# A language-model tower on one core: token numbers laid out by partition, opening transfers in one queue, three gathers and the last batch's slots issued earlier

## The chip, the cores and the metric

The kernel runs on one core of a Trainium2 chip. A core has a matrix engine (TensorE, PE), a vector engine (VectorE, DVE), a scalar engine (ScalarE, ACT), GpSimd (POOL), a sync engine that mostly issues transfers (SyncE, SP), and 16 DMA engines. Each engine runs its own instructions in program order and waits on semaphores. Results of matmuls land in PSUM; everything else lives in the on-chip memory SBUF. The metric is the device time of one execution in microseconds (us), as the median of several runs.

## The reference

The reference looks up 4,096 token numbers (8 batches of 512) in a table of 64 coordinates, projects them to 192 channels and normalises them, adds a linear attention with random features, and adds a mixture of experts that sends each token to one of 8 experts.

```
basin = basin_coords[token_ids]                       # (8, 512, 64)
h = rms_norm(basin @ proj_w.T) * norm_w               # (8, 512, 192)

x = layernorm(h)
q, k, v = split(x @ W_qkv)                            # 12 heads of 16
q1 = features(q), k1 = features(k)                    # exp(q @ proj_mat.T - |q|^2/2 - max) + eps, 44 features a head
out = (q1 @ (k1.T @ v)) / (q1 @ sum(k1))
h = h + out @ W_proj + b_proj

x = layernorm(h)
probs = softmax(x @ router_w); e = argmax(probs); p = max(probs)
h = h + p * (relu(x @ wi[e]) @ wo[e])                 # 192 -> 768 -> 192
```

The maximum in k1 is over all tokens of all batches, so no batch of queries can be finished before all keys were seen.

## The kernel before

Everything is in `lm_tower`, one block of straight code and short loops for each engine. A batch has 512 tokens, as 128 partitions by 4 (`TPB`): partition p holds tokens 4p to 4p+3 of each batch. The program has an opening and three phases.

**Opening.** SP loads the token numbers (L415, into `idx_i`, 128 partitions by 8 batches by 4) and the first part of the constants and small weights (L416, into `cst`); ACT's queue loads `wqkv` (L664). SP then waits for `wqkv` and loads the rest (L418 to L420). DVE turns the token numbers into table indices in four operations (L855 to L858, signal `idx_r`) and, when `cst` is there, makes the first projection weights `pw` (L861, L862). PE warms up with 12 matmuls of ones (L1318), waits for `pw` (L1324), and folds the weights into combined ones; its first use of `wqkv` is L1337.

**Keys, step_a.** For each batch POOL gathers the table rows of the 512 tokens in four indirect transfers of 128 rows (`gather`, L493). DVE splits them (L877, L878), PE transposes and multiplies, DVE reduces to two numbers per token (`stats`: `quad`, `qs`, `rms2`, then `pow_in` by the copy L896 and by L897), and POOL raises them to the power -1/2 (`power`, L501). A batch's scores need that power. POOL also sums and weighs the values (L525 to L532) that the state matmul L1407 reads. POOL's order at the start is: gathers of batches 0 and 1, the first gather of batch 2, the power of batch 0, three gathers of batch 2, two of batch 3; then `step_a(0)`: the power of batch 1, two gathers of batch 3, four of batch 4.

**Queries, step_b.** For each batch b, PE makes the features, the attention output in two halves (`attend`, L1552, signal `ek_r`), its transposes (`attn_t`, L1561) and the output projection (`project`, L1573). DVE normalises each half (`normalise`, L1127 and L1128), adds the residual (`row_sums`, L1138), takes row statistics (L1146, L1151) and routes (`route`: which expert; L1077 to L1094, signal `cnt_r`). `route_slot(b)` makes the scaled logits `dscl` (L1105) and the place of each token in its expert's list, from a prefix sum in PSUM that it reads with L1108 (signal `pref_used`; `project` of the next batch overwrites that bank and waits for it); `gate(b)` takes the softmax's sum from ACT's exponential (L784, `pexp`) and completes the row. POOL gives the row's scale and number (`row_tail`, L598, L599, signal `std_r`) and then scatters the rows to `slots` in device memory (`send`, L565). ACT, in its own order, does the exponential L784 of batch b-1 and then copies the transposes of batch b out of PSUM (L733), which `project` reads.

The last batch, b=7, differs: `first_table` (L1185 to L1202) makes a table of the first 7 expert tiles from the first 6 batches' counts. SP reads it (L442) and loads these tiles' rows from `slots` (L447). DVE loads expert weights for the first two (`first_weights`, L1169), and `normed(0)` (L1161) normalises the first rows when they have landed.

**Experts, step_c.** 39 tiles of 128 rows, in pairs: PE transposes the rows (L1651), computes the hidden layer (`hidden`, L1663 and L1668), applies the second weights (L1693). ACT copies transposes (L799) and applies relu (L823); DVE adds up (L1305); POOL scatters to the output (L636). The first two pairs interleave with the routing of batch 7: PE's prefix sums for batch 7 (`last_places`) come behind the second transposes, and ACT's relu of pair 0 comes behind the exponential of batch 7 (L817), which needs `dscl` of batch 7. In the routing of batch 7 DVE does `normed(1)` and the weights of pair 1 between routing steps, and `normed(2)` at the head of `route_slot(7)`.

## Time and profile before

| | |
|---|---|
| median of 3 runs | 460.24 us (458.68 to 460.33) |
| the profiled execution | 457.83 us, span 456.0 us |
| PE busy | 411.5 us (90%) |
| DVE, POOL, ACT busy | 240.5, 195.7, 189.1 us |
| chain that ended last | PE 71%, DVE 13%, POOL 5%, issue 4%, ACT 2%, DMA 2% |
| mean granted TensorE clock | 0.972 |

The profile is of one execution. Its span runs from the first to the last instruction; the 1.8 us by which the execution is longer lie around it. Busy time counts what an engine executes. In the timeline a row gives start, duration, engine, source line, operation, output and inputs, and in brackets how long the engine stood idle before it and what released it. The keys take from about 24 to 122 us, the queries until about 266 us, the experts the rest.

### The profile page before, as it was taken

To read this page: it belongs to the slowest core of one execution; us is meant where nothing else is said; L and a number is where in the kernel's file an instruction comes from. 1 tells how busy PE (TensorE), PEld (TensorE's weight loads), DVE (VectorE), ACT (ScalarE), POOL (GpSimd) and SP (SyncE) were. 2 spreads that over 40 slices of the span, in tenths; PEclk is the share of its full clock that TensorE was granted. 3 is DMA by queue.
4 is the path that set the end of the run, shared out by engine and by line. 5 is a ranking of instruction groups with operands and counts; after the bars stand their busy time and mean duration, and the time that the engine had idled before them with its cause. 6 is when DMAs were issued, how large, how long until landed. Compare 5 with 4: busy or idle time off the path is not lost.

```text
span 456.0 us, 10201 instructions
## 1 busy us (share of the span) xinstructions
PE 411.5 (90%) x3110; PEld 375.2 (82%) x3111; DVE 240.5 (53%) x814; ACT 189.1 (41%) x442; POOL 195.7 (43%) x228
## 2 busy tenths in 40 slices
PE   7977889997899999999998588999999999999970
PEld 6866667785798988989987588999999999999970
DVE  1258888886657786786687465332332242232110
ACT  3237666776545445346344115234224324323200
POOL 5347888564235457457547033221221222122130
PEclk9989999999999999999999788999999999999996
DMA  5329311000089801101101213211111121111000
GB/s 118 17 65 128 21 13 14 0 0 2 27 208 278 252 2 37 37 0 39 37 2 38 65 37 111 64 48 46 37 36 35 29 60 47 36 54 44 19 24 0
DMA packets 29889, 24.26 MB, mean 53 GB/s; under 512 B 4383, under 2 KB 27987, under 8 KB 29858
## 3 DMA queue, kind: packets, MB, share of 16 engines
q1 hardware_dynamic: 25218, 15.89, 13.1%
q0 software_dynamic: 4432, 7.55, 8.3%
q10 hardware_dynamic: 208, 0.44, 0.4%
q8 instruction: 15, 0.25, 0.2%
q14 instruction: 16, 0.13, 0.1%
HBM read 15.81 MB, written 8.74 MB: 54 GB/s over the span
## 4 chain that ended last, share of the span: by engine, by line
PE 71%; DVE 13%; POOL 5%; issue 4%; ACT 2%; DMA 2%; SPq 1%; DVEq 0%; POOLq 0%; ACTq 0%
PE psum L1693 17%; PE psum L1663 12%; PE psum L1668 7%; PE psum L1552 5%; PE psum L1573 5%; PE psum L1370 4%; PE psum L1371 3%; PE psum L1651 3%; POOL basin_all L493 2%; DVE rmax L989 2%; PE psum L1532 2%; PE psum L1534 2%; PE psum L1407 2%; PE psum L1533 2%; DVE cnt L1094 1%
## 5 line engine op out<-in xcount | busy, mean ns | idle before, releaser
L636 POOL DMA_INDIRECT out<-ev_flat,oidx x39 | 39.2, 1004 | 128.0 <-DVE ev_flat L1305 73.3
L1693 PE MATMUL psum<-w_all,s_flat 128*128 x468 | 79.3, 326 | 0.0
L1693 PEld LDWEIGHTS psum<-w_all,s_flat 128*128 128x128 f32 x468 | 75.6, 190 | 0.1
L823 ACT ACTIVATE s_flat<-psum 128x384 f32<-128x384 f32 x78 | 32.0, 496 | 99.0 <-PE psum L1668 99.0
L1305 DVE SCALAR_TENSOR_TENSOR ev_flat<-psum,ev_flat 128x192 f32<-128x192 f32 x39 | 16.3, 418 | 102.6 <-PE psum L1693 102.6
L1663 PE MATMUL psum<-ev_flat,wi_room 128*128 128x128 f32 x468 | 57.3, 280 | 3.4 <-ACT ev_flat L799 3.4
L1663 PEld LDWEIGHTS psum<-ev_flat,wi_room 128*128 128x128 f32 x468 | 56.4, 197 | 3.8 <-issue 3.8
L565 POOL DMA_INDIRECT slots<-row,slot x32 | 32.3, 1010 | 50.8 <-issue 33.6
L1552 PE MATMUL psum<-kv,features_sb 128*128 128x102 f32 (+1 forms) x320 | 39.5, 276 | 2.0 <-POOL features_sb L606 1.6
L1552 PEld LDWEIGHTS psum<-kv,features_sb 128*128 128x128 f32 x320 | 37.8, 192 | 3.4 <-issue 1.7
L493 POOL DMA_INDIRECT basin_all<-in_L_tok_basin_coords,idx x32 | 31.1, 973 | 12.5 <-issue 8.9
L1037 DVE TENSOR_REDUCE smax<-psum 128x6 f32<-128x264 f32 x64 | 26.3, 429 | 14.5 <-PE psum L1371 13.7
L1668 PE MATMUL psum<-ev_flat,wi_room 64*128 64x128 f32 x468 | 31.5, 281 | 0.0
L774 ACT ACTIVATE features_sb<-psum 128x512 f32<-128x512 f32 x40 | 23.9, 598 | 15.8 <-PE psum L1534 12.2
L1668 PEld LDWEIGHTS psum<-ev_flat,wi_room 64*128 64x128 f32 x468 | 27.7, 187 | 2.4
L1573 PE MATMUL psum<-wp,at 97*128 97x200 f32 (+1 forms) x128 | 26.9, 359 | 2.9 <-ACT at L733 2.9
L1169 DVE COPY wi_room<-w_all 128x768 f32 x39 | 21.9, 560 | 13.9 <-issue 12.8
L1370 PE MATMUL psum<-f_b_hi,xt 128*128 128x264 f32 (+1 forms) x96 | 27.8, 316 | 1.0 <-ACT xt L733 0.8
L1371 PE MATMUL psum<-f_b_lo,xt 128*128 128x264 f32 (+1 forms) x96 | 28.1, 303 | 0.0
L606 POOL TENSOR_SCALAR features_sb<-features_sb 128x1024 f32<-128x1024 f32 (+1 forms) x24 | 21.9, 913 | 13.3 <-ACT features_sb L774 8.6
L1573 PEld LDWEIGHTS psum<-wp,at 97*128 97x128 f32 (+1 forms) x128 | 23.7, 208 | 3.3 <-ACT at L733 3.3
L989 DVE TENSOR_REDUCE rmax<-psum 128x1 f32<-128x528 f32 x32 | 22.4, 701 | 3.0 <-PE psum L1371 2.8
(261 smaller groups left out, 818.0 us busy)
## 6 DMA issues: line engine op xcount, KB each, us to landing
w_all<-in_L_ffn_wo SPq DMA_DIRECT2D x8, 576.0 KB
ev_flat<-slots SPq DMA_DIRECT2D x39, 102.0 KB, 2.0
w_all<-in_L_ffn_wi SPq DMA_DIRECT2D x16, 192.0 KB, 6.2
w_all<-in_L_ffn_wi SPq DMA_DIRECT2D x16, 96.0 KB, 6.3
slots<-blank SPq DMA_DIRECT2D x8, 102.0 KB, 2.4
slots<-blank SPq DMA_DIRECT2D x1, 714.0 KB, 5.4
out<-ev_flat,oidx POOLq DMA_INDIRECT x39, 2.3
basin_all<-in_L_tok_basin_coords,idx POOLq DMA_INDIRECT x32, 3.6
```

The costliest lines, as they stand in the source:

```text
L493: g.indirect_dma_start(out=basin_all[:, b, j, :], out_offset=None, in_=coords, in_offset=bass.IndirectOffsetOnAxis(ap=idx[:, b, j:j + 1], ...
L565: g.indirect_dma_start(out=slots, out_offset=bass.IndirectOffsetOnAxis(ap=slot[u][:, j:j + 1], axis=0), in_=row[u][:, j, :], in_offset=Non ...
L636: g.indirect_dma_start(out=out_rows, out_offset=bass.IndirectOffsetOnAxis(ap=oidx[u][:, 0:1], axis=0), in_=orow[u], in_offset=None, bounds ...
L823: a.activation(hid[u % 2][k].rearrange("p (g r) n -> p r g n", r=2)[:, r], bank(hb[k][r], DF // 2).rearrange("p (g n) -> p g n", n=P), ACT ...
L989: link(v.tensor_reduce(rmax[u][:, j:j + 1], psum[:, q:q + 2, 0:HALF], AX.XY, ALU.max))
L1370: mm(dst, lhsT=lhsT, rhs=f_hi[name][:, c0:c1], start=True, stop=False)
L1371: return mm(dst, lhsT=lhsT, rhs=f_lo[name][:, c0:c1], start=False, stop=True)
L1552: ins = mm(where, lhsT=eq[:, i, j * P:(j + 1) * P], rhs=weights, start=jj == 0 and i == 0, stop=jj == 1 and i == CH - 1, skip_group_check= ...
L1573: ins = mm(psum[:, (7, 5)[pair], jj * EXT:(jj + 1) * EXT], lhsT=at[pair][0:rows, (jj * 2 + k) * P:(jj * 2 + k + 1) * P], rhs=wp[0:rows, k, ...
L1663: mm(psum[:, hb[k][f % 2], f // 2 * P:(f // 2 + 1) * P], lhsT=wi_now[u][k][:, f * P:(f + 1) * P], rhs=xe[k][:, f % 2, :], start=f < 2, sto ...
L1668: ins = mm(psum[:, hb[k][f % 2], f // 2 * P:(f // 2 + 1) * P], lhsT=wi_now[u][k][r, DF + f // 2 * P:DF + (f // 2 + 1) * P], rhs=xe[k][r, 1 ...
L1693: ins = mm(bank(yb[k], D), lhsT=hid[u % 2][k][:, f, :], rhs=wo_all[:, bass.ds(e, 1), f, :].rearrange("p e n -> p (e n)"), start=f == 0, st ...
```

## The change

Five things change. The token numbers are rearranged before they are handed to the kernel, so that a partition's 32 numbers lie in one run of 128 B; they were 8 runs of 16 B per partition. `wqkv` is loaded by SP, third in its queue, and no longer by ACT. The three remaining gathers of batch 2 stand ahead of the first power on POOL. `pow_in` is written by the addition itself, without the tile `rms2` and the copy L896. And in the last batch DVE's order is changed.

```
-            with nc.allow_non_contiguous_dma(reason="runs of 4 ids"):
-                sp.dma_start(idx_i[:], ids.rearrange("b (p j) -> p b j", j=TPB)).then_inc(ids_in, 16)
+            sp.dma_start(idx_i[:], ids.rearrange("p (b j) -> p b j", j=TPB)).then_inc(ids_in, 16)
             sp.dma_start(cst[:, 0:C_PACK], consts[:, 0:C_PACK]).then_inc(w_in, 16)
+            sp.dma_start(wqkv, w_qkv.rearrange("(k p) n -> p k n", p=KC)).then_inc(w_qkv_in, 16)
             sp.wait_ge(w_qkv_in, 16)
...
             gather(0)
             gather(1)
-            gather(2, (0,))
+            gather(2)
             pool.wait_ge(pool_const, 10)
             power(0)
-            gather(2, (1, 2, 3))
             gather(3, (0, 1))
...
-            act.dma_start(wqkv, w_qkv.rearrange("(k p) n -> p k n", p=KC)).then_inc(w_qkv_in, 16)
...
-                link(v.tensor_scalar(rms2[:], qs[:, :, 0], EPS_RMS, None, ALU.add))
-
-                v.tensor_copy(pow_in[:, 0:TPB], rms2[:])
-                v.scalar_tensor_tensor(out=pow_in[:, TPB:2 * TPB], in0=rms2[:], scalar=EPS_LN, in1=qs[:, :, 1],
+                link(v.tensor_scalar(pow_in[:, 0:TPB], qs[:, :, 0], EPS_RMS, None, ALU.add))
+                v.scalar_tensor_tensor(out=pow_in[:, TPB:2 * TPB], in0=pow_in[:, 0:TPB], scalar=EPS_LN, in1=qs[:, :, 1],
                                        op0=ALU.mult, op1=ALU.add).then_inc(pow_in_r, 1)
...
                 if isinstance(b, int) and b == NB - 1:
                     first_table()
+                    route_slot(b - 1, 1 - u)
+                    normalise(b, 0)
+                    gate(b - 1, 1 - u)
+                    normalise(b, 1)
                     first_weights()
-                    normalise(b, 0)
-                    normalise(b, 1)
                     normed(0, 0, 0)
-                    route_slot(b - 1, 1 - u)
-                    gate(b - 1, 1 - u)
```

On DVE, in the last batch, from the end of `first_table`: L1169 are the weight copies, L1127 and L1128 `normalise`, L1161 `normed(0)`, L1105 to L1115 `route_slot(6)`. Before:

```order
538 L1202 TENSOR_TENSOR step<-took 1x8
542 L1169 COPY wi_room<-w_all 128x768
546 L1169 COPY wi_room<-w_all 128x768
547 L1127 RECIPROCAL zr<-psum 128x24
548 L1128 TENSOR_TENSOR attn<-psum,zr 128x384
549 L1127 RECIPROCAL zr<-psum 128x24
550 L1128 TENSOR_TENSOR attn<-psum,zr 128x384
551 L1161 TENSOR_SCALAR ev_flat<-ev_flat 128x192 x2
552 L1105 TENSOR_TENSOR dscl<-dlog,row 128x32
558 L1115 TENSOR_TENSOR slot<-rank,sbase 128x4
559 L1120 TENSOR_REDUCE psm<-pexp 128x4
```

After, at the same place:

```order
532 L1202 TENSOR_TENSOR step<-took 1x8
533 L1105 TENSOR_TENSOR dscl<-dlog,row 128x32
539 L1115 TENSOR_TENSOR slot<-rank,sbase 128x4
540 L1127 RECIPROCAL zr<-psum 128x24
541 L1128 TENSOR_TENSOR attn<-psum,zr 128x384
542 L1120 TENSOR_REDUCE psm<-pexp 128x4
544 L1127 RECIPROCAL zr<-psum 128x24
545 L1128 TENSOR_TENSOR attn<-psum,zr 128x384
549 L1169 COPY wi_room<-w_all 128x768
553 L1169 COPY wi_room<-w_all 128x768
554 L1161 TENSOR_SCALAR ev_flat<-ev_flat 128x192 x2
```

`dscl` and the slots went from behind `normed(0)` to the head, the weight copies from the head to behind the second normalise.

On POOL, at the start of the keys, where L493 is a gather and L501 the power. Before:

```order
17 L493 DMA basin_all<-in_L_tok_basin_coords,idx 128x64 [waits idx_r]
18 L493 DMA basin_all<-in_L_tok_basin_coords,idx 128x64 x7
19 L493 DMA basin_all<-in_L_tok_basin_coords,idx 128x64 [waits gathered0]
21 L501 TENSOR_TENSOR scales<-pow_in,neg_half 128x8 [waits pow_in_r,pool_const]
22 L493 DMA basin_all<-in_L_tok_basin_coords,idx 128x64 x3
23 L493 DMA basin_all<-in_L_tok_basin_coords,idx 128x64 [waits gathered1]
```

After (the same lines are L497 and L505 there):

```order
17 L497 DMA basin_all<-in_L_tok_basin_coords,idx 128x64 [waits idx_r]
18 L497 DMA basin_all<-in_L_tok_basin_coords,idx 128x64 x7
19 L497 DMA basin_all<-in_L_tok_basin_coords,idx 128x64 [waits gathered0]
20 L497 DMA basin_all<-in_L_tok_basin_coords,idx 128x64 x3
22 L505 TENSOR_TENSOR scales<-pow_in,neg_half 128x8 [waits pow_in_r,pool_const]
23 L497 DMA basin_all<-in_L_tok_basin_coords,idx 128x64 [waits gathered1]
```

Three gathers went from behind the power to ahead of it; no wait was added.

## Rows read from the trace of the kernel before

**Rows 1.** Timeline of the opening: start us, us, engine, line, op, tiles [idle before].
```profile
0.71 0.46 SPq L415 DMA_DIRECT2D idx_i<-in_x  x1
...
1.08 2.93 PE L1318 MATMUL psum<-ones 128*128 128x128 f32 x12 [1.08 <-POOL inv_d L475]
...
1.23 0.61 SPq L416 DMA_DIRECT2D cst<-in_consts  x1
...
5.01 0.18 DVE L855 TENSOR_SCALAR idx_f<-idx_i 128x32 f32<-128x32 int32 x1 [4.89 <-DMA idx_i<-in_x]
...
5.63 0.16 DVE L861 COPY pw<-cst 96x16 f32<-96x16 f32 x1
...
6.17 0.91 PE L1324 MATMUL psum<-pw,inv_d 96*96 96x72 f32 x4 [2.17 <-DVE pw L862]
...
9.36 1.91 PE L1337 MATMUL psum<-gt,wqkv 96*96 96x128 f32 x8
```

**Rows 2.** Transfers by line: count, KB each, median us from issue to landing.
```profile
ev_flat<-slots SPq DMA_DIRECT2D x39, 102.0 KB, 2.0
...
wqkv<-in_L_attn_W_qkv ACTq DMA_DIRECT2D x1, 432.0 KB, 4.0
...
cst<-in_consts SPq DMA_DIRECT2D x1, 155.5 KB, 4.1
```

**Rows 3.** Timeline of DVE in the last batch.
```profile
251.66 0.15 DVE L1202 TENSOR_TENSOR step<-took 1x8 f32<-1x8 f32 x1
...
253.72 0.56 DVE L1169 COPY wi_room<-w_all 128x768 f32 x1 [0.24 <-issue]
...
255.34 0.56 DVE L1128 TENSOR_TENSOR attn<-psum,zr 128x384 f32<-128x384 f32 x1
...
258.62 0.38 DVE L1161 TENSOR_SCALAR ev_flat<-ev_flat 128x192 f32<-128x192 f32 x1 [0.30 <-DMA ev_flat<-slots]
...
258.91 0.18 DVE L1105 TENSOR_TENSOR dscl<-dlog,row 128x32 f32<-128x32 f32 x1
...
259.99 0.18 DVE L1121 RECIPROCAL row<-psm 128x4 f32<-128x4 f32 x1
...
263.05 0.76 DVE L1138 SCALAR_TENSOR_TENSOR row<-h,ratio,psum 128x200 f32<-128x200 f32 x2 [2.87 <-PE psum L1573]
...
265.63 0.76 DVE L1138 SCALAR_TENSOR_TENSOR row<-h,ratio,psum 128x200 f32<-128x200 f32 x2 [0.91 <-PE psum L1573]
...
270.55 0.57 DVE L1094 TENSOR_TENSOR cnt<-cnt,onehot 128x8 f32<-128x8 f32 x3
...
272.33 0.67 DVE L1161 TENSOR_SCALAR ev_flat<-ev_flat 128x192 f32<-128x192 f32 x2 [1.20 <-PE psum L1651]
```

**Rows 4.** Timeline of PE and ACT there.
```profile
259.13 0.23 ACT L784 ACTIVATE pexp<-dscl 128x32 f32<-128x32 f32 x1 [11.52 <-DVE dscl L1105]
...
259.90 5.70 PE L1573 MATMUL psum<-wp,at 96*128 96x200 f32 x16 [2.85 <-ACT at L733]
...
267.17 2.92 PE L1663 MATMUL psum<-ev_flat,wi_room 128*128 128x128 f32 x24 [0.78 <-ACT ev_flat L799]
...
275.62 4.54 PE L1663 MATMUL psum<-ev_flat,wi_room 128*128 128x128 f32 x24 [2.61 <-ACT ev_flat L799]
```

**Rows 5.** Window: us, busy (count) of PE, PEld, DVE, ACT, POOL, granted clock, DMA.
```profile
256.00:266.00 10.00, 7.14 (x23) 6.60 (x24) 3.73 (x19) 2.13 (x5) 4.00 (x4) 0.50 0.40 105
```

**Rows 6.** Timeline of POOL in the first batches.
```profile
27.69 1.68 POOL L501 TENSOR_TENSOR scales<-pow_in,neg_half 128x8 f32<-128x8 f32 x1 [10.53 <-DVE pow_in L897]
...
36.60 1.68 POOL L501 TENSOR_TENSOR scales<-pow_in,neg_half 128x8 f32<-128x8 f32 x1 [0.90 <-DVE pow_in L897]
...
45.76 1.02 POOL L525 TENSOR_TENSOR vsum<-val 128x384 f32<-128x384 f32 x1
```

**Rows 7.** Line L896, ns min/median/max, first and last start us.
```profile
L896 DVE COPY pow_in<-rms x8: 170/170/172, 27.3 to 98.3; 128x4 f32<-128x4 f32 x8
```

**Rows 8.** Timeline of POOL beside two of DVE's copies L1169, at 288.92 and 289.81.
```profile
289.12 1.36 POOL L636 DMA_INDIRECT out<-ev_flat,oidx  x1 [2.58 <-DVE oidx L1298]
```

More of the change, by code:

```diff
@@ L124, in packed, with by_partition @@
     return a
+def by_partition(ids):
+    return np.ascontiguousarray(np.asarray(ids).reshape(NB, P, TPB).transpose(1, 0, 2).reshape(P, NB * TPB))
 def bc(ap, axis, n):
@@ L232, in lm_tower @@
         nb_now = sb("nb_now", [P, 1])
-        rms2 = sb("rms2", [P, TPB])
         dmax = sb("dmax", [P, TPB])
@@ L1711 @@
     for name in _INS:
-        a = np.ascontiguousarray(inputs[name])
+        a = by_partition(inputs[name]) if name == "x" else np.ascontiguousarray(inputs[name])
         arrays[f"in_{name}"] = a
```

## The prediction, made before the changed kernel had run

> **What bounds the kernel now.** I read the timeline of the opening first, then the DMA landings, then POOL's and VectorE's timelines at the two places where code moves, and last the clock. The reader is to see that the kernel is one chain with TensorE (PE) on it nearly everywhere (the page's chain gives PE 71%), and that PE stands idle at two places which this change touches.
>
> At the start PE runs its first 12 warm-up matmuls until 4.01 us and then waits 2.17 us for the first projection weights, which VectorE (DVE) makes [rows 1]. DVE is held by the token numbers: it sat 4.89 us until they had landed, did the four index operations, and began on the weights at 5.63. The constants (cst) had landed by then: issued at 1.23, landing 4.1 us later, so 5.33 [rows 1, 2].
>
> At the other end of the attention phase, in the last batch (b=7), DVE is done with the first tile table (L1202) at 251.81, fetches expert weights, normalises both halves of the attention output (until 255.90), and then stands in `normed(0,0,0)` (L1161), which needs rows that a DMA is still bringing: the second tile's come at 258.62, and it ends at 259.0 [rows 3]. Only behind that does it issue `dscl` (L1105, 258.91). ScalarE (ACT) has waited 11.52 us for exactly this instruction [rows 4], and in ACT's own order the exponential L784 stands ahead of the copies of the transposed attention output (L733) that PE's projection L1573 needs. So PE projects from 259.90, at half clock (0.50 granted between 256 and 266, that is 1.2 instead of 2.4 GHz): 5.70 us for the two projections [rows 4, 5]. The expert phase behind this is PE back to back, so what is won here stays won.
>
> **The change part by part.**
>
> *Opening transfers.* The ids now are 128 runs of 128 B instead of 1,024 of 16 B. A 102 KB transfer of 128 rows lands in 2.0 us [rows 2]; the ids are a sixth of that in as many rows, so I take 2.0: 0.71 + 2.0 = 2.71. The index operations took 5.63 - 5.01 = 0.62, so DVE is free for the weights at 3.35. The constants (155.5 KB) no longer share the DMA engines with wqkv from the start; by size between the 102 KB row (2.0) and the 432 KB row (4.0) they need 2.0 + 53.5/330 x 2.0 = 2.3 us: 1.23 + 2.3 = 3.55. Bounds: 2.0 us (3.23) and their present 4.1 us (5.33). DVE then starts the weights at 3.57 to 3.6 instead of 5.63 and PE its first real matmul at 6.17 - 2.05 = 4.12, just behind the warm-up's end at 4.01. Ends: 6.17 - 4.01 = 2.16 us at most, 5.63 - 5.35 = 0.3 at least. I take 2.0 us. From there to the end of the preparation PE waits for nothing but itself. wqkv is now third in the queue: issued at about 1.9, landing 4.0 later, at 5.9; PE's first use is L1337 at 9.36, 3.2 us behind L1324, so it wants wqkv at 7.3 and is covered by 1.4 us [rows 1]. ACT loses its issue instruction, POOL's gathers start up to 2 us earlier, and `w_rest`, now behind a later wqkv, is used only after the first batch's keys: all beside the path.
>
> The Trainium skill ("DMA: Bandwidth & Descriptors", section "Issuing engines are not separate DMA queues") says that transfers of any issuing engine share the same 16 DMA engines and interleave, and that several issuers only save sequencer time. By it, giving up ACT's queue costs only the issue, and the gain is in the order alone. Its section "Anatomy of one DMA" puts the fixed cost at about 2.0 us plus bytes over 436 GB/s; an estimate from that page has the constants at 1.23 + 2.4 = 3.6 and the sum would be the same.
>
> *Three gathers ahead of the first power.* POOL sat 10.53 us before the first `power` (L501, 27.69). The six gathers between the second power's end (38.28) and L525 (45.76) took 7.48 us, 1.25 each; three more are 3.7 us and fit [rows 6]. Their wait on the first batch's gathers is one that the batch's first gather already made. What they leave free is the stretch before the second power at 36.60, which waited 0.9 us for DVE and not for POOL. From 36.60 on POOL is the chain and carries the same six gathers, so it comes to L525 at 45.76 as before, whatever happened earlier. Batch 2's rows are there earlier for DVE's split (L877), but behind it DVE and PE run into that POOL chain. Bounds 0 and the 0.9 us that POOL waited; I take 0.
>
> *One small copy less per batch.* L896 is 170 ns, eight times, 1.36 us in all [rows 7]; its successor starts before it ends, and in the second and third batch POOL is late anyway. Bounds 0 to 1.36; I take 0.3.
>
> *Last batch.* New order on DVE behind 251.81: `route_slot(6)`, normalise, `gate(6)`, normalise, weights, `normed(0)`. Routing and gate took 258.91 to 260.17 = 1.26 us, both normalises 254.28 to 255.90 = 1.62, so the second normalise ends at 254.7 instead of 255.90 [rows 3]. `dscl` goes out at 251.85, ACT's exponential is over by 252.3, and its copies are free to follow each transpose at once. PE's projection also waits for `pref_used`, which `route_slot(6)` gives, now at 252. PE then transposes up to 255.4 and projects until about 258.2, at full clock (half of 5.70 is 2.85), 7.4 us before the present 265.60. The two weight copies took 254.28 - 251.81 = 2.47: 257.2, still ahead of the second rows' landing at 258.62. So `normed(0)` stays at 259.0 and now is the bound: moving it back to before the row sums means DVE begins them at 259.0, not 263.05.
> Two chains run from there. PE and ACT: from the projection's end to L1663 it was 265.60 to 267.17 = 1.57, so the hidden layer starts at 260.6; from its start to DVE's `normed(2)` it was 272.33 - 267.17 = 5.16, so 265.75. DVE: from L1138 at 263.05 to the end of L1094 at 271.12 it was 8.07, less the 0.91 it waited for the second projection: 7.16, so 266.2. DVE is the later one. From `normed(2)` to PE's second hidden layer it was 275.62 - 272.33 = 3.29: 269.5 instead of 275.62. I take 6.1 us. The sends of batch 6 move up with the gate by 6 us; that batch's rows are read by later tiles only.
> What speaks against it: the two 128x768 copies now lie beside those sends. An indirect DMA beside such copies took 1.36 us and then waits its usual gap, where one of the six gathers took 1.25 with it; by a gap of 0.3 that is 0.4 more [rows 6, 8]. Four sends from 255 on end at 255 + 4 x 1.25 + 4 x 0.4 = 261.6. POOL's next task, L598 of the last batch, needs the row statistics that DVE has some 3.4 us behind 259.0, so it is done at about 264; DVE asks for it at 266.7, a slack of 2.7, and it stays hidden. That is the rule of the Trainium skill ("SBUF — State Buffer", section "SBUF: two separate sides"): a VectorE operation in a two-port mode locks GpSimd out of the shared port pair, and so starves the descriptors of its DMAs. By row and rule alike the copies delay a send, not the chain, as long as that slack holds.
>
> Sum: 2.0 + 0 + 0.3 + 6.1 = 8.4 us off the profiled execution's 457.83 (span 456.0): 449.4. The median of the runs is 460.24, 2.4 above that execution: 451.8.
>
> **The rivals.** (a) *The clock falls in the new order too.* PE has gaps before the first hidden layer (rows landing, then ACT's copy), in all some 1.8 us between 258.2 and 260.6; now it waited 2.85 us in one piece there [rows 4]. The second hidden layer at half clock took 4.54 us for what the first did in 2.92, so one such stretch in the projections or first layer costs 1.6 to 2.9 us: gain 5.5 to 6.8, some 454.1. For: a gap of about 2.4 us stays before the second layer. Against: none of the new gaps is as long as the present one. (b) *The opening does not move*, because the constants land where they did, or PE's clock does not follow the shifted work: 0.3 instead of 2.0, 453.5. (c) *More than the sum*: the second hidden layer escapes its half clock as well, 1.6 us more: 450.2. (d) *Slower*: POOL, not DVE, becomes the bound in the last batch. Sends that start at 255 end at 260; each one delayed by more than the 2.7 us slack goes into the chain one for one. To end slower than before they must be late by 2.7 + 8.4 = 11 us, that is almost 3 us for each of four; the row shows 0.4. Its time would be 461 and above. (e) *Only the copy and the opening count*, as something else holds `dscl`, above all `std_r`, which POOL must have given by then: 2.3 off the median, 457.9.
>
> **How the numbers follow.** Main case 0.60 (450 to 453.3 on its own), (a) 0.14, (b) 0.12, (c) 0.08, (d) 0.02, (e) 0.04. Predicted 451.8. The range takes in (a) to (c) and a drift of the median: 449.4 to 455.2. About 0.5% is what a measurement here tells from no change, 2.3 us, where (e) lies; half of it counts as the same: faster 0.96, same 0.02, slower 0.02.
>
> **What would show it.** PE's first matmul on the weights at about 4.1 and its wait there near zero; batch 2's gathers over by 20 us and POOL still back to back from its second power to L525; ACT's wait for `dscl` in the last batch gone, the two projections in about 2.9 us; DVE's wait for rows still ahead of L1161 and the row sums right behind; the second hidden layer some 8 us earlier in all. Wrong would be: the projections again at half clock, a new wait of DVE on L598 of POOL, or PE waiting for wqkv.

## The result, and the profile after

The changed kernel takes 445.76 us as the median of its four runs; the kernel before took 459.46 beside it (four runs, 457.95 to 460.33). The four runs are not one group: 440.63 and 441.33, and 450.22 and 450.20. The comparison counts the two low ones, so its ratio, 0.9601 with an interval of 0.9548 to 0.9654, speaks for these; why there are two groups is the main question below. The mean granted clock does not tell them apart: it is 0.971 for the run of 440.63 and for both runs of 450.2. The prediction was 451.8, in a range of 449.4 to 455.2: the sign was right, the size of the median was not. In six later runs of the same kernel the median was 451.02, beside a kernel before of 456.59.

The execution in the profile is the one of 440.63 us. Page of the changed kernel: the span, the busy times, and PE and its granted clock in 40 slices.

```profile
span 438.8 us, 10194 instructions
...
PE 402.0 (92%) x3110; PEld 367.7 (84%) x3111; DVE 240.4 (55%) x806; ACT 189.1 (43%) x442; POOL 196.3 (45%) x228
...
PE   8798998988999999999998879999999999999970
...
PEclk9979999999999999999999989999999999999995
```

The span is 17.2 us shorter than the 456.0 of before. PE has the same number of matmuls, 3110, and its busy time is 9.5 us less than the 411.5 of before. So more than half of the gain is not idle time taken away, it is matmuls that ran faster. Where they did is seen in the opening. Timeline of PE, DVE and ACT in the changed kernel, columns as in [rows 1].

```profile
1.08 2.93 PE L1318 MATMUL psum<-ones 128*128 128x128 f32 x12 [1.08 <-POOL inv_d L479]
2.60 0.18 DVE L857 TENSOR_SCALAR idx_f<-idx_i 128x32 f32<-128x32 int32 x1 [2.48 <-DMA idx_i<-in_x]
3.71 0.17 DVE L863 COPY pw<-cst 96x16 f32<-96x16 f32 x1 [0.40 <-DMA cst<-in_consts]
4.26 0.56 PE L1324 MATMUL psum<-pw,inv_d 96*96 96x72 f32 x4 [0.25 <-DVE pw L864]
6.04 1.04 PE L1337 MATMUL psum<-gt,wqkv 96*96 96x128 f32 x8
11.43 1.04 PE L1337 MATMUL psum<-gt,wqkv 96*96 96x128 f32 x8
13.85 0.60 ACT L652 ACTIVATE bt<-psum 128x512 fp32r<-128x512 f32 x1 [0.96 <-PE psum L1376]
```

And the same stretch in the kernel before, with the rows that [rows 1] left out:

```profile
11.84 2.10 PE L1343 MATMUL psum<-bd,ft 96*128 96x264 f32 x4
19.27 1.92 PE L1337 MATMUL psum<-gt,wqkv 96*96 96x128 f32 x8
20.98 1.91 PE L1318 MATMUL psum<-ones 128*128 128x128 f32 x8
23.54 0.65 PE L1318 MATMUL psum<-ones 128*128 128x128 f32 x3
23.79 0.60 ACT L649 ACTIVATE bt<-psum 128x512 fp32r<-128x512 f32 x1 [2.18 <-PE psum L1376]
```

The same eight matmuls of L1337 took 1.91 us before [rows 1] and 1.04 after. From L1324 to ACT's copy of `bt`, the end of the preparation, it was 23.79 - 6.17 = 17.62 us before and 13.85 - 4.26 = 9.59 after. PE waited for hardly anything in either. Before, PE ran its whole preparation at the lower of its two levels, 1.2 GHz, and came to 2.4 GHz only at the very end of it; in this execution of the changed kernel it was at 2.4 GHz from its first real matmul. The 12 matmuls of ones took 2.93 us in both, so the difference is to be seen only behind them. The window view does not show that: it gives the kernel before a granted clock of 1.00 here (columns as in [rows 5]).

```profile
6.00:16.00 10.00, 9.83 (x34) 8.28 (x35) 2.15 (x8) 1.27 (x3) 7.77 (x8) 1.00 0.51 79
```

What POOL saw of it. Timeline of POOL in the changed kernel:

```profile
17.55 0.94 POOL L497 DMA_INDIRECT basin_all<-in_L_tok_basin_coords,idx  x1 [0.30 <-DVE pow_in L897]
18.61 1.68 POOL L505 TENSOR_TENSOR scales<-pow_in,neg_half 128x8 f32<-128x8 f32 x1
...
26.61 1.85 POOL L505 TENSOR_TENSOR scales<-pow_in,neg_half 128x8 f32<-128x8 f32 x1 [3.84 <-DVE pow_in L897]
...
35.77 1.01 POOL L528 TENSOR_TENSOR vsum<-val 128x384 f32<-128x384 f32 x1
```

The second power comes at 26.61 instead of 36.60 [rows 6], 9.99 us earlier, nearly all of it 1.91 of landing and 8.03 of PE's speed; the chain behind it (L525 before, L528 after) is earlier by the same 9.99. At the end of the first tile table (L1202) it is 10.61, from 251.66 to 241.05. The rest of the gain lies in the last batch. Timeline of DVE, ACT and PE there:

```profile
241.05 0.15 DVE L1202 TENSOR_TENSOR step<-took 1x8 f32<-1x8 f32 x1
241.24 0.19 DVE L1105 TENSOR_TENSOR dscl<-dlog,row 128x32 f32<-128x32 f32 x1
241.46 0.23 ACT L786 ACTIVATE pexp<-dscl 128x32 f32<-128x32 f32 x1 [4.42 <-DVE dscl L1105]
244.45 0.31 DVE L1127 RECIPROCAL zr<-psum 128x24 f32<-128x24 f32 x1 [1.14 <-PE psum L1552]
245.88 2.88 PE L1573 MATMUL psum<-wp,at 96*128 96x200 f32 x16
247.61 0.78 DVE L1161 TENSOR_SCALAR ev_flat<-ev_flat 128x192 f32<-128x192 f32 x2
248.31 0.73 DVE L1138 SCALAR_TENSOR_TENSOR row<-h,ratio,psum 128x200 f32<-128x200 f32 x2
249.99 2.92 PE L1663 MATMUL psum<-ev_flat,wi_room 128*128 128x128 f32 x24 [0.78 <-ACT ev_flat L801]
254.78 0.57 DVE L1094 TENSOR_TENSOR cnt<-cnt,onehot 128x8 f32<-128x8 f32 x3
255.26 0.67 DVE L1161 TENSOR_SCALAR ev_flat<-ev_flat 128x192 f32<-128x192 f32 x2
258.56 4.21 PE L1663 MATMUL psum<-ev_flat,wi_room 128*128 128x128 f32 x24 [2.10 <-ACT ev_flat L801]
```

Set against L1202 of each execution: `normed(0)` ends 7.34 us behind it in both (259.0 - 251.66 and 248.39 - 241.05), bound by the rows' transfer (an equality of this pair: in the other profiles with the new order it was 7.5 to 8.5, with the old one 7.2 to 7.8); the row sums (L1138) begin at 7.26 instead of 11.39; the projections took 2.88 instead of 5.70 [rows 4]; and the second hidden layer begins at 17.51 instead of 23.96. From L1202 to the end of the span it is 197.75 instead of 204.34: 6.6 us. So the 17.2 us are 1.9 + 8.0 in the opening, 0.7 from there to L1202, and 6.6 in the last batch.

The stretch between, from the copy of `bt` to L1202, took 227.87 before and 227.20 after. Over all fourteen profiles of this document it lies between 227.05 and 231.63 us, so two executions can differ by up to 4.6 us there, and a time alone does not tell surely how the opening went. The four from 230.0 up (`e1`, `e10`, `e15`, `e16`, below) have a granted clock of 0.59 to 0.73 from 35 to 45 us, where before has 1.00; but `e4` has 0.68 there and took 228.2.

### The profile page after: what moved, and what is told of

The parts are those of the page before. It is cut to its first block, busy times and chain, and to the rows that moved or that the text cites. A ratio compares the mean times of both kernels' runs of the same rounds, so it can differ in the third digit from the quotient of the medians.

```text
span 438.8 us, 10194 instructions
## 1 busy us (share of the span) xinstructions
PE 402.0 (92%) x3110; PEld 367.7 (84%) x3111; DVE 240.4 (55%) x806; ACT 189.1 (43%) x442; POOL 196.3 (45%) x228
## 4 chain that ended last, share of the span: by engine, by line
PE 69%; DVE 14%; POOL 5%; issue 4%; ACT 2%; DMA 2%; SPq 1%; DVEq 1%; POOLq 0%; ACTq 0%
PE psum L1693 17%; PE psum L1663 12%; PE psum L1668 7%; PE psum L1552 6%; PE psum L1370 5%; PE psum L1573 4%; PE psum L1371 4%; PE psum L1651 2%; POOL basin_all L497 2%; PE psum L1532 2%; PE psum L1534 2%; PE psum L1407 2%; PE psum L1533 2%; DVE rmax L989 2%; DVE cnt L1094 1%
## 5 line engine op out<-in xcount | busy, mean ns | idle before, releaser
L1663 PE MATMUL psum<-ev_flat,wi_room 128*128 128x128 f32 x468 | 56.9, 279 | 2.9 <-ACT ev_flat L801 2.9
L1663 PEld LDWEIGHTS psum<-ev_flat,wi_room 128*128 128x128 f32 x468 | 55.9, 195 | 3.1 <-issue 3.1
L1552 PE MATMUL psum<-kv,features_sb 128*128 128x102 f32 (+1 forms) x320 | 41.2, 284 | 2.0 <-POOL features_sb L609 1.8
L1552 PEld LDWEIGHTS psum<-kv,features_sb 128*128 128x128 f32 x320 | 39.5, 199 | 3.5 <-POOL features_sb L609 1.8
L497 POOL DMA_INDIRECT basin_all<-in_L_tok_basin_coords,idx x32 | 31.0, 968 | 9.9 <-issue 8.4
L1169 DVE COPY wi_room<-w_all 128x768 f32 x39 | 21.8, 560 | 13.5 <-issue 12.3
L809 ACT ACTIVATE wi_room<-w_all 128x384 f32 x39 | 20.4, 524 | 8.9 <-issue 5.6
L1573 PE MATMUL psum<-wp,at 97*128 97x200 f32 (+1 forms) x128 | 24.1, 332 | 0.0
```

Source lines behind the costliest of these rows:

```text
L497: g.indirect_dma_start(out=basin_all[:, b, j, :], out_offset=None, in_=coords, in_offset=bass.IndirectOffsetOnAxis(ap=idx[:, b, j:j + 1], ...
L1552: ins = mm(where, lhsT=eq[:, i, j * P:(j + 1) * P], rhs=weights, start=jj == 0 and i == 0, stop=jj == 1 and i == CH - 1, skip_group_check= ...
L1573: ins = mm(psum[:, (7, 5)[pair], jj * EXT:(jj + 1) * EXT], lhsT=at[pair][0:rows, (jj * 2 + k) * P:(jj * 2 + k + 1) * P], rhs=wp[0:rows, k, ...
L1663: mm(psum[:, hb[k][f % 2], f // 2 * P:(f // 2 + 1) * P], lhsT=wi_now[u][k][:, f * P:(f + 1) * P], rhs=xe[k][:, f % 2, :], start=f < 2, sto ...
```

## Experiments

Twelve kernels ran, in three comparisons, each with its own runs of the kernel before, whose medians were 458.14 (17 runs), 456.59 (11) and 458.10 (23). Spans and times within the program are from the profiled execution of each.

### The parts alone

**The opening transfers alone** (`e1_opening`): the kernel before with the token numbers by partition and `wqkv` third in SP's queue.

```
-            sp.dma_start(idx_i[:], ids.rearrange("b (p j) -> p b j", j=TPB)).then_inc(ids_in, 16)
+            sp.dma_start(idx_i[:], ids.rearrange("p (b j) -> p b j", j=TPB)).then_inc(ids_in, 16)
             sp.dma_start(cst[:, 0:C_PACK], consts[:, 0:C_PACK]).then_inc(w_in, 16)
+            sp.dma_start(wqkv, w_qkv.rearrange("(k p) n -> p k n", p=KC)).then_inc(w_qkv_in, 16)
...
-            act.dma_start(wqkv, w_qkv.rearrange("(k p) n -> p k n", p=KC)).then_inc(w_qkv_in, 16)
```

> The kernel before with the opening alone changed: token numbers by partition, wqkv third in SP's queue. Theory A (the surplus is TensorE's clock in the preparation, which runs at full clock only in executions in which the first warm-up matmuls have raised it and the first real matmul follows closely): two groups of times, about 450 us (1.9 for the earlier weights plus about 8 for preparation at full clock) and about 458; in a fast profile the matmuls L1337 take about 0.11 us each. Rival B (the earlier landing itself gives the 9.9 us, in every execution): all runs near 449. Rival C (the surplus comes from the gathers or the copy): all runs near 458, preparation at half clock.

Measured: median 454.83, 3.3 less than the 458.14 beside it, but the twelve runs spread from 446.51 to 457.71, and three lie apart at 446.5, 448.8 and 449.2. Two groups were expected; a fourth run at 451.7 stands between them. The profiled one (457.71) shows PE's first real matmul (L1328 here) at 4.38 instead of 6.17 and then the slow preparation. Timeline of PE and DVE:

```profile
4.38 0.92 PE L1328 MATMUL psum<-pw,inv_d 96*96 96x72 f32 x4 [0.36 <-DVE pw L866]
...
7.57 1.92 PE L1341 MATMUL psum<-gt,wqkv 96*96 96x128 f32 x8
...
37.29 0.52 DVE L881 CAST split<-basin_all 128x256 fp32r<-128x256 f32 x1 [2.22 <-DMA basin_all<-in_L_tok_basin_coords,idx]
38.33 1.12 PE L1380 MATMUL psum<-cst,split 128*128 128x128 f32 x4 [2.53 <-DVE split L882]
```

The gain was there and was given back. The second power came at 33.55, 3.05 us earlier than before, yet L1202 stands at 251.57, where before has 251.66: PE waited 2.53 us for `split` at 38.33, ran at half clock behind it, and the window from 35 to 45 has a granted clock of 0.59 where before has 1.00. DVE had waited there for batch 2's rows, whose gathers stand behind the first power in this kernel. So the moved transfers do what was predicted, 1.8 us at L1328, and what the clock does behind them differs between executions by more than that. None of the three low runs was profiled; that they had the preparation at full clock is inferred from their times.

**The last batch alone** (`e2_last`): the kernel before with the new order in the last batch.

```
                     first_table()
+                    route_slot(b - 1, 1 - u)
+                    normalise(b, 0)
+                    gate(b - 1, 1 - u)
+                    normalise(b, 1)
                     first_weights()
-                    normalise(b, 0)
-                    normalise(b, 1)
                     normed(0, 0, 0)
-                    route_slot(b - 1, 1 - u)
-                    gate(b - 1, 1 - u)
```

> The kernel before with the last batch's new order alone. Every theory here: the opening as before (first power of POOL at about 27.7 us), and 6.1 to 6.5 us less from the second hidden layer on, about 453. If the surplus over the forecast lay in the last batch, it would be 10 or more.

Measured: 451.29 (450.65 to 453.51), ratio 0.9888 (0.9821 to 0.9956), 6.9 us by the medians. Timeline of PE:

```profile
252.27 2.88 PE L1573 MATMUL psum<-wp,at 96*128 96x200 f32 x16
...
258.02 4.54 PE L1663 MATMUL psum<-ev_flat,wi_room 128*128 128x128 f32 x24 [0.78 <-ACT ev_flat L799]
```

The span is 448.8, 7.2 less than before's. From L1202 to the end it was 200.1, so 4.2 of the 7.2 are the last batch in this execution: the projections run fast, but the first hidden layer now falls to half clock, 4.54 for 2.92. That is rival (a); `e6_after_warm1`, below, shows another case of it. The other 3.0 came in the opening, where PE rose to full clock in the middle of the preparation: 14.1 us from L1324 to `bt` instead of 17.6, with nothing changed there. It rose between L1356 (2.77 us as before) and L1359 (0.63 instead of 1.01), at some 16.5 us. The opening was expected to be as before, so that part of the expectation missed: the kernel before, too, does not always run its opening at one level.

### The clock in the opening

**The kernel before with a longer warm-up** (`e4_before_warm14`): nothing is moved; 28 matmuls of ones ahead of the preparation instead of 12.

```
             pe.wait_ge(pool_const, 2)
-            keep_warm(6)
+            keep_warm(14)
             pe.wait_ge(prep_v, V_PW)
```

> The kernel before with 14 warm-up matmuls of ones instead of 6, which keep TensorE busy until the projection weights are there at 6.1 us; nothing is moved earlier. Theory A: the clock has risen when the preparation starts and it runs in about 9.5 instead of 17.6 us, so the first power comes at about 19.7 instead of 27.7 and the time is about 452, with no transfer changed. Rival B: 460 as before. A weaker form of A, in which the rise is a matter of chance: both values among the runs.

Measured: 451.86 (six runs, 450.08 to 452.48), ratio 0.9876 (0.9826 to 0.9926). Timeline of PE:

```profile
1.08 6.34 PE L1318 MATMUL psum<-ones 128*128 128x128 f32 x28 [1.08 <-POOL inv_d L475]
7.21 0.53 PE L1324 MATMUL psum<-pw,inv_d 96*96 96x72 f32 x4
...
8.95 1.04 PE L1337 MATMUL psum<-gt,wqkv 96*96 96x128 f32 x8
```

The first real matmul comes 1.0 us later than before, the preparation takes 9.5 instead of 17.6, and the kernel gains 6.3 us. This is the decisive run: PE's speed in the preparation is worth about 8 us by itself, with no transfer, gather or order touched: by the profiles, 8.1 gained and 1.0 paid for the longer warm-up. (The profiled executions, 457.83 and 452.44, differ by 5.4 only, as the first hidden layer of the last batch took 4.27 us in the one of `e4` instead of 2.92.)

**The changed kernel again** (`e12_after_again`), the very same code, beside the three that follow.

> The changed kernel once more, unchanged, beside these: for how its times are spread. Theory A: from 440 to 451 by the moment of the rise, either end and some between; the profile's opening shows half clock up to that moment and its time follows: 440.6 if the rise is before 4.3 us, some 450 if it comes only near the end of the preparation.

Measured: 451.02 (447.85 to 454.79), ratio 0.9862 (0.9820 to 0.9903). None of the six is near 441. Timeline of DVE and PE in the profiled one (450.86):

```profile
4.78 0.17 DVE L863 COPY pw<-cst 96x16 f32<-96x16 f32 x1 [1.53 <-DMA cst<-in_consts]
5.33 0.92 PE L1324 MATMUL psum<-pw,inv_d 96*96 96x72 f32 x4 [1.32 <-DVE pw L864]
...
8.52 1.91 PE L1337 MATMUL psum<-gt,wqkv 96*96 96x128 f32 x8
...
18.43 1.92 PE L1337 MATMUL psum<-gt,wqkv 96*96 96x128 f32 x8
```

The preparation took 17.61 us, the 17.62 of before to the hundredth. The constants landed 3.6 us after their issue, where the first execution had them in 2.5, so PE waited 1.32 us for them instead of 0.25. The last batch was as in the other execution: 198.0 from L1202 to the end. The 451.02 is close to the predicted 451.8, but that is in part luck: beside the kernel before of its own comparison (456.59) the gain is 5.6 us, not the 8.4 of the sum, and in this execution the opening and the keys brought 0.7 of the 2.3 that were put on them (L1202 at 251.00, 251.66 before). The difference to the 440.63 is the opening (8.0 of preparation and 1.1 of landing, of 10.2).

**The changed kernel with 18 and with 28 matmuls of warm-up** (`e5_after_warm9` with `keep_warm(9)`, `e9_after_warm14` with `keep_warm(14)`; the edit is the line above).

> The changed kernel with 9 warm-up matmuls instead of 6: TensorE is busy without a gap from 1.1 us until the weights are there at 4.2 us. Theory A: the two groups of the changed kernel (440.6 to 441.3 and 450.2) become one near 441, at most 0.5 us above the lower. Rival B: no change, both groups stay, or all runs are some 0.4 us longer.

> The changed kernel with 14 warm-up matmuls instead of 6. Theory A (the time hangs on the moment at which TensorE's clock rises, which differs from execution to execution; 14 matmuls, about 6.1 us at half clock, end it before the preparation starts): preparation from 7.2 us at full clock in every run, second power of POOL at about 28.6 us against 26.6 in the changed kernel's profile, times within 2 us of each other around 442.5, none near 450. Rival (something else than the start, as the last batch, makes the two groups of the changed kernel): the spread of 440 to 452 stays.

Measured: with 18, 444.46, still in two groups (441.07, 442.70, 443.86, 445.05; 451.45, 452.44), where one had been expected. With 28, 445.25 (443.70 to 449.37), ratio 0.9761 (0.9717 to 0.9806), without a gap between groups (the highest, 449.37, stands somewhat apart; its opening was not profiled), although PE begins its real work 2.7 us later than in the execution of 440.63. The expectation was closer than that: 442.5, within 2 us; the median is 2.7 above it and the runs span 5.7. Timeline of PE with 28:

```profile
1.08 6.03 PE L1318 MATMUL psum<-ones 128*128 128x128 f32 x28 [1.08 <-POOL inv_d L479]
6.95 0.48 PE L1324 MATMUL psum<-pw,inv_d 96*96 96x72 f32 x4
...
8.65 1.04 PE L1337 MATMUL psum<-gt,wqkv 96*96 96x128 f32 x8
```

**The changed kernel with hardly a warm-up** (`e6_after_warm1`, `keep_warm(1)`, two matmuls): does the warm-up decide which group an execution falls in, or the work behind it?

> The changed kernel with a single warm-up matmul of ones instead of 6, so that TensorE is idle from about 1.5 us until the weights are there. Theory A (the preparation's own matmuls do not raise the clock early, the warm-up does): the preparation at half clock until late in every run, first power of POOL near 26, all times from 449 to 453 and none near 441. Rival (the 2 of 10 fast executions of the changed kernel have another cause, as faster landings): some runs near 441 here too.

Measured: 452.21 (450.28 to 454.45), none near 441. L1324 started at 4.63 after an idle wait of 2.75; L1337 took 1.92 and 1.91; the clock rose only in the blocks of ones at the end of the preparation. The last batch was worse too in this execution: the projections took 4.24 us for 2.88, with a granted clock of 0.50 from 250 to 258, the row sums waited for them, and from L1202 to the end it was 201.7. So the 452.21 is not the price of the opening alone. With none of 6 runs here and 2 of 10 with 12 matmuls of ones, the counts point to the warm-up, but are too few to show it alone. Timeline of PE and DVE:

```profile
255.51 4.24 PE L1573 MATMUL psum<-wp,at 96*128 96x200 f32 x16
258.50 0.76 DVE L1138 SCALAR_TENSOR_TENSOR row<-h,ratio,psum 128x200 f32<-128x200 f32 x2 [1.05 <-PE psum L1573]
```

**A leaner version** (`e14_warm14_lean`): 28 matmuls of ones at the start, and the small blocks of ones inside the preparation left out.

```
-            keep_warm(6)
+            keep_warm(14)
...
-            keep_warm(2)
...
-            keep_warm(4, 6)
```

> As e9_after_warm14, without the 2 and the 4 matmuls of ones that stand inside the preparation. If the clock, once raised, stays up through the preparation without them, they only cost their 0.5 and 0.9 us there: about 1.4 us below e9_after_warm14, 443.8. If they are what keeps it up: half clock again somewhere before the first power, 446 to 452.

Measured: 444.51 (441.60 to 445.97), ratio 0.9729 (0.9675 to 0.9782). PE stayed at full clock without the inner blocks (L1336, the former L1337, took 1.11 and 1.04). It keeps the gain of `e9` and has no run above 446; it was expected 1.4 us below `e9`. By the traces its preparation is 1.2 us shorter (8.34 against 9.50); the medians are 0.7 apart, but come from two comparisons. The version with the old gathers, below, is its equal (444.61), and also has no run above 446. Both beat the kernel before, and the one with the old gathers beats the changed kernel's 451.02 in the same comparison.

### The parts on top of a fixed opening

With 28 matmuls of ones every profile has the preparation at full clock, in 9.5 us (8.3 in `e14`), so the other parts can be priced. The first real matmul still comes between 6.01 and 6.95 us in them (7.21 in `e4`), as the ones themselves take from 5.09 to 6.34.

**Old order in the last batch** (`e10_warm14_old_last`: `e9` with the last batch's diff above undone) and **old place of the gathers** (`e11_warm14_old_gathers`):

```
-            gather(2)
+            gather(2, (0,))
             pool.wait_ge(pool_const, 10)
             power(0)
+            gather(2, (1, 2, 3))
             gather(3, (0, 1))
```

> As e9_after_warm14, with the old order of the last batch on VectorE. With the clock's rise out of the way, this measures the last batch alone: 6.1 us by the forecast, 6.45 by the two profiles; so about 6.4 us above e9_after_warm14, near 449, again within 2 us.

> As e9_after_warm14, with three of batch 2's gathers behind the first power again. Forecast and theory A: no difference (within 0.3 us), as POOL is the chain from its second power on with the same work. Rival (the earlier gathers carry part of the gain): 0.5 to 1 us longer. Other rival (they hold up the first power, which came 1.1 us behind its input in the changed kernel): up to 1.1 us shorter.

Measured: 450.64 with the old last batch and 444.61 with the old gathers, beside 445.25 with all parts new. The last batch is worth 5.4 us by the medians (some 6.4 was expected); from L1202 to the end the traces have 204.35 and 198.4, 5.9 apart. The two profiled executions differ by 8.8, the rest of it ahead of L1202, where both kernels have the same code. The gathers' place is worth nothing on top of this opening: without the move the kernel was 0.6 faster, which is within the spread of the runs. That does not settle it for the opening with 12 matmuls. The move does take a wait away: in all seven profiles with the old place (before, `e1`, `e2`, `e4`, `e11`, `e15`, `e16`) DVE waited for batch 2's rows, from 0.25 us in `e11` to 2.75 in `e15`, and in none of the seven with the new one. In `e1` the wait was 2.22 us and PE fell to half clock behind it. What the move is worth beside the moved transfers alone, no run shows.

**The token numbers alone** (`e15_ids_only`) and **`wqkv` alone** (`e16_wqkv_only`): which of the two halves of `e1` lets the transfers land earlier? The edits are the first pair of lines of the diff of `e1`, and the rest of it.

> The kernel before with the token numbers laid out by partition and wqkv still on ACT's queue. Read for the landings: if the runs of 16 B are what made the first transfers slow, the numbers land in 1.9 us and the constants in 2.5 to 3 although wqkv runs beside them; if wqkv's company did it, the constants still take some 4 us. Time by the clock's chance, 449 to 458.

> The kernel before with wqkv third in SP's queue and the token numbers still in runs of 16 B. If the short runs are the cause, numbers and constants land after some 4 us as before and TensorE's first real matmul stays near 6.2; if wqkv's company is, the constants land in 2.5.

Measured: 455.89 (452.40 to 461.41) and 458.08 (453.68 to 462.65), ratios 0.9974 (0.9930 to 1.0018) and 1.0004 (0.9962 to 1.0046) beside the kernel before: neither is told from no change by its time. Their landings differ all the same. Transfers by line, of the token numbers alone, and then of `wqkv` alone, columns as in [rows 2]:

```profile
wqkv<-in_L_attn_W_qkv ACTq DMA_DIRECT2D x1, 432.0 KB, 3.9
...
cst<-in_consts SPq DMA_DIRECT2D x1, 155.5 KB, 3.9
idx_i<-in_x SPq DMA_DIRECT2D x1, 16.0 KB, 2.5
```

```profile
wqkv<-in_L_attn_W_qkv SPq DMA_DIRECT2D x1, 432.0 KB, 4.0
...
cst<-in_consts SPq DMA_DIRECT2D x1, 155.5 KB, 2.8
idx_i<-in_x SPq DMA_DIRECT2D x1, 16.0 KB, 2.3
```

Each is one execution, and the constants' landing varies in the same code. But over all fourteen profiles the two cases stay apart: with `wqkv` issued by ACT the constants took 3.9 to 4.5 us (`before`, `e2`, `e4`, `e15`), with `wqkv` behind them 2.3 to 3.8 (the ten others). With `wqkv` out of ACT's queue the token numbers land in 2.3 us though they are still 1,024 runs of 16 B, and the constants in 2.8 instead of 4.1 [rows 2]. With the new layout and `wqkv` still beside them, the token numbers land in 2.5, but the constants stay at 3.9. PE's first real matmul was at 5.62 with the layout alone and at 4.63 with `wqkv` alone; with both, 4.38 and 4.26.

## Why the prediction was right or wrong

**The step that failed** is in the opening: "From there to the end of the preparation PE waits for nothing but itself." That was true, and from it the prediction moved the preparation as one block of fixed length. Its length was not fixed. It is 17.6 us at half clock (before, and the changed kernel in `e12`) and 9.5 to 9.6 at full clock (the changed kernel's first profile, `e4`, `e5`, `e9`, all with their end at the copy of `bt`), and 14.1 where the clock rose in the middle (`e2`). The opening term was 2.0; the profiled execution has 1.9 + 8.0. That is the whole of the miss of 8.8 us on the profiled execution (440.63 against 449.4), less small change; the median of 445.76 lies between two groups of two. Rival (b) spoke of PE's clock in the opening only as a way to lose the 2.0 us, not as 8 us to be had.

**Why it was missed.** The rows were at hand: L1337 took 1.91 us for eight matmuls of 128 columns before [rows 1], while L1663, with the same number of columns, took 2.92 for 24 [rows 4], half as long for each. The prediction looked at the clock only in the last batch, where the granted clock showed it; for the opening that view has 1.00, and no duration there was set against one of later.

**What is shown, and what is open.** Shown, by `e4`: the warm-up alone, with nothing else changed, brings the preparation to full clock and is worth 6.3 us. By their times, 2 of the changed kernel's 10 runs and 3 of the 12 of `e1` had such an opening; with 18 matmuls of ones 4 of 6; with 28, in five kernels, all five profiles had it and none of the 30 runs is clearly without; with 2, none of 6. In the kernel before, whose PE stands idle 2.17 us behind the 12 matmuls of ones, none of the 51 runs in the three comparisons was clearly of it (the lowest 452.72, where 8.0 off the profiled 457.83 would be 449.8), though with 4.6 us of variation between the opening and L1202 a time near 453 does not rule it out. The three later comparisons ran each on another chip, and of the variants only those with 28 matmuls of ones ran on all three, so it is not ruled out that a part of these counts is the chip's. The counts suggest that the shorter idle time is what lets some executions of the changed kernel start the preparation at full clock, so that the wait that the change removes cost more than itself. That is argued, not shown: the one profile with 12 ones and a full-clock preparation had 0.25 us of idle time, but `e1` had 0.36 and half clock, and no run isolates that idle time with everything else equal; `wqkv` alone had it at 0.62 and none of its 9 runs was near the 448 that such an opening would give. What makes one execution rise and the next not, with the same code, these runs do not settle. An earlier landing of the constants may be part of it (2.5 us in the execution of 440.63, 3.6 in the profiled one of `e12`), but `e1` had them in 2.6 and `wqkv` alone in 2.8, and both profiles show half clock.

The Trainium skill ("TensorE: Matmul & The Clock Gate", section "What's actually happening") says of the start of a kernel that the number of slow matmuls differs from run to run of the same kernel, and that the ramp may be put at under 1% of the span. This case agrees with the first: 17.61 and 9.59 us for the same preparation. It does not agree with the second: 8.0 of 440.63 us is 1.8%, and here that was the largest single term.

**The other steps.** The transfers: PE's first real matmul came at 4.26 where 4.12 was predicted, 1.91 us of the 2.0; the token numbers landed in 1.9 us (2.0 predicted) and the constants in 2.5 (2.3). The reason given was too coarse. The prediction gave the two parts one price; the runs of each alone indicate that the company of `wqkv` held both transfers and the layout only the first. `wqkv` in time: right, PE had no wait at L1337. The copy L896: the powers of the first batches are 9.99 us earlier and those of the eighth batch 10.27 (98.56 to 88.29), so 0.28 lie between them, which fits the predicted 0.3; no run has the copy alone. The gathers: 0 predicted, and 0 measured by `e11`, where the wait that they can take away was only 0.25 us. The prediction counted POOL's waits alone; it left out DVE's wait for batch 2's rows, 0.88 us before and 2.22 with the opening transfers moved (`e1`), and with 12 matmuls of ones what that is worth stays open. The margin it relied on was gone in the execution of 440.63, where the first power stood 1.1 us behind its input at 17.50, because gathers were still going out; no cost of that is to be seen, as the second power then waited 3.84 us for DVE.

The last batch: 6.1 predicted, 6.6 by the first pair of profiles, 5.4 by the medians of `e9` and `e10`, 5.9 by their traces. Its mechanism held: `normed(0)` is bound by the rows' transfer, at the same 7.34 us behind L1202 in this pair, and the row sums follow at once. From there DVE reaches the end of L1094 in 7.04 us (7.16 predicted) and `normed(2)` in 6.95 from L1138. Half clock did not go away, in this execution it moved: PE ran L1552 slowly from about 239.4 to 242.9 (granted clock 0.72, 0.50, 0.50 and 0.57 in the four microseconds from 239), DVE waited 1.14 us for it at 244.45, and this hid behind the rows' transfer.

**The rivals.** (a), a new half-clock stretch in the last batch, was seen in two of the eight profiles with the new order: in `e2`, in the first hidden layer, where the last batch gained 4.2 instead of 6.6, and in `e6`, in the projections, where it gained 2.6. In the other six the projections took 2.9 and the first hidden layer 2.92. (b) fell in the execution of 440.63, where the opening moved by 1.91 us; in the profile of `e12` half of it held, as the constants took 3.6 us to land and PE's first real matmul came only 0.84 us earlier. (c) fell: the second hidden layer kept its half clock (4.21, and 4.54 in `e9`); the time came out below its 450.2 for another reason. (d) fell: POOL's next task waited for DVE, not the other way. Timeline of POOL in the changed kernel, the send beside the copies and the task behind it:

```profile
247.01 1.30 POOL L568 DMA_INDIRECT slots<-row,slot  x1 [0.30 <-issue]
248.62 0.97 POOL L568 DMA_INDIRECT slots<-row,slot  x1 [0.30 <-issue]
251.83 1.41 POOL L601 TENSOR_TENSOR row<-ve,neg_half 128x4 f32<-128x4 f32 x1 [2.24 <-DVE ve L1075]
```

One send was 0.33 us longer beside the weight copies, where 0.4 had been put for each of four. (e) fell: nothing else held `dscl`, it went out at 241.24, right behind L1202.

## What to carry to other kernels

Before an opening is moved, compare the time of one matmul in it with that of the same shape later: here it was twice as long, at half clock, though the granted clock read 1.00, and the opening's cost changed by more than what was moved in it. That a short idle wait ahead of the first real matmul costs more than its own length is likely here, but not shown. A warm-up that bridges to the first real matmul, even one that delays it by a microsecond, brought 6.3 us here and left no second group of times. And when the runs of one kernel fall in two groups, take a profile of each and run the same code again beside its variants before crediting a part of the change: here the same code came out 14 us below the kernel before, and 6.

## What was not expected of the hardware

The granted clock read 1.00 through a stretch in which 128-column matmuls took 0.24 us each instead of 0.13; only their durations told the level. A transfer from another engine's queue, issued at the same time, held a 16 KB transfer (2.3 us without it, 4.3 with it) and the 155.5 KB behind it (2.8 against 4.1), and the large transfer lost little by going last: 3.5 us from an issue at 1.64, where it had taken 4.0 from one at 0.71. The constants' landing time varied between executions of the same code, 2.5 and 3.6 us (3.8 in `e5`, which has the same transfers). And PE, almost without idle from 6.17 us on, was still at half clock at 19.27; it rose in the blocks of 128-column ones at the end of the preparation (L1318 at 23.54, three in 0.65 us, after eight in 1.91). In `e2`, with the same opening, it rose among the matmuls of 96 rows, at some 16.5 us, so the ones are not needed for it.
